# Each expert's matrix product as seven quarter-size products in place of eight

### What is the reference?

```
x = x + attention(layernorm(x))          # x: 4 x 4096 x 1024, 16 heads of 64
u = layernorm(x).reshape(-1, 1024)
g = softmax(u @ gate_w + gate_b);  g = g * (g >= 0.1);  g = g / sum(g)
for e in range(8):
    out = out + g[:, e:e + 1] * (u @ expert_w[e] + expert_b[e])    # expert_w[e]: 1024 x 1024
x = x + out
```

### What was edited?

The 2048 tokens, the 1024 features and the 1024 columns are each halved. An expert is then seven products (`PROD`) of 1024 tokens, 512 features and 512 columns: each names a token operand, one or two blocks of the weight that are added or subtracted, and the one or two quarters of `acc` that its result is added to, with sign. Five token operands are sums or differences of quarters (`SUMS`). They are formed once, since all experts use the same tokens: PE adds the bf16 parts of both quarters with the identity (`identb`, or its negative `nidb`) into `psX`, ACT and DVE split the result again; these 40 units stand between the first product tiles, each two tiles behind. Weight blocks are added by DVE in `est` (`weight_sum`) ahead of the split. The gates' transposes and the bias terms are spread over 16 products, and the output leaves in four quarters.

```diff
+    HT = NT // 2
+    HC = DC // 2
+    HQ = QH // 2
+    NPR = 7
+    NK = NE * NPR
...
+        wgh = [at("wgh%d" % i, 64 * K1 + 8 * K1 * i, [128, HC * TB], BF16) for i in range(2)]
+        wgl = [at("wgl%d" % i, 68 * K1 + 8 * K1 * i, [128, HC * TB], BF16) for i in range(2)]
+        est = [at("est%d" % i, 80 * K1 + 2 * K1 * i, [128, TB]) for i in range(NEST)]
...
+        PROD = (("A11", (0, 1), (1, 1), -1, ((0, 1, 1), (1, 1, 1))),
+                ("A22", (1, 0), (0, 0), -1, ((0, 0, 1), (1, 0, 1))),
+                ("N1", (0, 0), (1, 1), 1, ((0, 0, 1), (1, 1, 1))),
+                ("A21", (0, 0), None, 0, ((1, 0, 1), (1, 1, -1))),
+                ("N2", (0, 0), (0, 1), 1, ((1, 1, 1),)),
+                ("A12", (1, 1), None, 0, ((0, 0, -1), (0, 1, 1))),
+                ("N3", (1, 0), (1, 1), 1, ((0, 0, 1),)))
+        SUMS = (("N1", "A11", "A22", 1), ("N2", "A21", "A11", -1), ("A21", "A21", "A22", 1),
+                ("N3", "A12", "A22", -1), ("A12", "A11", "A12", 1))
+        NU = len(SUMS) * 8
+        ULAG = 2
+        SUM_OF = {"N1": 0, "N2": 1, "A21": 2, "N3": 3, "A12": 4}
...
+        for k in range(NK):
+            for j in range(HC):
+                blocks = [blk for blk in PROD[k % NPR][1:3] if blk is not None]
+                RAW_OF.append(range(len(RAWS), len(RAWS) + len(blocks)))
+                ADDS.append((ADDS[-1] if ADDS else 0) + len(blocks) - 1)
+                RAWS += [(k // NPR, blk, j, len(RAW_OF) - 1) for blk in blocks]
...
+            def weight_block(r):
+                ei, (i, h), j, n = RAWS[r]
+                if r >= NEST:
+                    e.wait_ge(vEw, RAWS[r - NEST][3] + 1)
+                c = i * HC + j
+                e.dma_start(est[r % NEST][:, :], we[ei, c * 128:(c + 1) * 128, h * TB:(h + 1) * TB]).then_inc(dE[r % NEST], 16)
...
+            def product_tile(k, t):
+                n = k * HT + t
+                name = PROD[k % NPR][0]
                 out = psP[(n // 2) % 2][:, (n % 2) * 512:(n % 2 + 1) * 512]
                 if n >= 4:
                     e.wait_ge(vY, n - 3)
                 else:
                     e.wait_ge(vX, NT - 1 + n // 2)
                 if t == 0:
-                    e.wait_ge(vEw, DC * (ti + 1))
-                if ti == 0:
+                    e.wait_ge(vEw, HC * (k + 1))
+                if k == 0:
                     e.wait_ge(vLo, 2 * (NLN + t + 1))
-                for c in range(DC):
-                    xs = slice(c * QH + t * 128, c * QH + (t + 1) * 128)
-                    ws = slice(c * TB, (c + 1) * TB)
-                    r = mm3(out, xh2[:, xs], xl2[:, xs], weh[sl][:, ws], wel[sl][:, ws], c == 0, c == DC - 1)
+                if k == 1 and t == 0:
+                    e.wait_ge(vLo, 2 * (NLN + NT))
+                if k < NPR and name in SUM_OF and t % 4 == 0:
+                    e.wait_ge(vC, 8 * SUM_OF[name] + t + 4)
+                for j in range(HC):
+                    ws = slice(j * TB, (j + 1) * TB)
+                    r = mm3(out, part(0, name, j, t * 128, 128), part(1, name, j, t * 128, 128),
+                            wgh[k % 2][:, ws], wgl[k % 2][:, ws], j == 0, j == HC - 1)
                 r.then_inc(tY, 1)
...
+            def sum_unit(r):
+                _, a, b, sign, u, j = unit(r)
+                if r >= 2:
+                    e.wait_ge(vC, r - 1)
+                else:
+                    e.wait_ge(vLo, 2 * (NLN + NT))
+                if r == 8:
+                    e.wait_ge(vS, 2)
+                out = psX[:, (r % 2) * 512:(r % 2 + 1) * 512]
+                e.matmul(out, identb[:, :], part(0, a, j, u * TB, TB), start=True, stop=False)
+                e.matmul(out, identb[:, :], part(1, a, j, u * TB, TB), start=False, stop=False)
+                w = identb if sign > 0 else nidb
+                e.matmul(out, w[:, :], part(0, b, j, u * TB, TB), start=False, stop=False)
+                e.matmul(out, w[:, :], part(1, b, j, u * TB, TB), start=False, stop=True).then_inc(tC, 1)
...
+            for n in range(2, NK * HT):
+                k, t = divmod(n, HT)
+                product_tile(k, t)
+                if n < NU + ULAG:
+                    sum_unit(n - ULAG)
...
+            def sum_upper(r):
+                name, _, _, _, u, j = unit(r)
+                a.wait_ge(tC, r + 1)
+                if r == 0:
+                    a.wait_ge(tPj, NT)
+                if r == 24:
+                    a.wait_ge(vBk, 2)
+                a.copy(part(0, name, j, u * TB, TB), psX[:, (r % 2) * 512:(r % 2 + 1) * 512]).then_inc(aC, 1)
...
+            def gates_signed():
+                v.drain()
+                v.tensor_single_scalar(ns_all[:, :], s_all[:, :], -1.0, ALU.mult)
+                v.tensor_single_scalar(nidb[:, :], identb[:, :], -1.0, ALU.mult).then_inc(vS, 1)
+                v.drain()
...
-            def add_expert_bias(h, t):
-                n = h * NT + t
-                o = acc[:, t * D + h * TB:t * D + (h + 1) * TB]
-                v.wait_ge(tBe, n + 1)
-                v.drain()
-                v.tensor_tensor(o, o, psE[:, :], ALU.add).then_inc(vBe, 1)
...
+            def weight_sum(k, j):
+                raws = RAW_OF[k * HC + j]
+                if len(raws) == 2:
+                    for r in raws:
+                        v.wait_ge(dE[r % NEST], 16 * (r // NEST + 1))
+                    a, b = (est[r % NEST][:, :] for r in raws)
+                    v.tensor_tensor(a, a, b, ALU.add if PROD[k % NPR][3] > 0 else ALU.subtract).then_inc(vEa, 1)
+            def weight_lower(k, j):
+                n = k * HC + j
+                ws = slice(j * TB, (j + 1) * TB)
                 v.wait_ge(aEw, n + 1)
-                v.tensor_tensor(wel[sl][:, c * TB:(c + 1) * TB], est[n % NEST][:, :],
-                                weh[sl][:, c * TB:(c + 1) * TB], ALU.subtract).then_inc(vEw, 1)
-            def add_expert(ti, t):
-                ei, h = divmod(ti, 2)
-                n = ti * NT + t
-                o = acc[:, t * D + h * TB:t * D + (h + 1) * TB]
+                v.tensor_tensor(wgl[k % 2][:, ws], est[RAW_OF[n][0] % NEST][:, :], wgh[k % 2][:, ws],
+                                ALU.subtract).then_inc(vEw, 1)
+            def add_product(k, t):
+                ei, m = divmod(k, NPR)
+                n = k * HT + t
                 v.wait_ge(tY, n + 1)
-                v.scalar_tensor_tensor(o, psP[(n // 2) % 2][:, (n % 2) * 512:(n % 2 + 1) * 512],
-                                       s_all[:, t * NE + ei:t * NE + ei + 1], o,
-                                       ALU.mult, ALU.add).then_inc(vY, 1)
+                for i, h, sign in PROD[m][4]:
+                    g = i * HT + t
+                    o = acc[:, g * D + h * TB:g * D + (h + 1) * TB]
+                    s = (s_all if sign > 0 else ns_all)[:, g * NE + ei:g * NE + ei + 1]
+                    r = v.scalar_tensor_tensor(o, psP[(n // 2) % 2][:, (n % 2) * 512:(n % 2 + 1) * 512],
+                                               s, o, ALU.mult, ALU.add)
+                r.then_inc(vY, 1)
+            def sum_lower(r):
+                name, _, _, _, u, j = unit(r)
+                v.wait_ge(aC, r + 1)
+                v.tensor_tensor(part(1, name, j, u * TB, TB), psX[:, (r % 2) * 512:(r % 2 + 1) * 512],
+                                part(0, name, j, u * TB, TB), ALU.subtract).then_inc(vC, 1)
...
+            gates_signed()
+            for n in range(NK * HT):
+                k, t = divmod(n, HT)
+                add_product(k, t)
+                if n == 2:
                     bias_lower()
-                if ti in (2, 3):
-                    add_expert_bias(ti - 2, t)
-                if ti + 1 < NTASK and t < DC:
-                    expert_weight(ti + 1, t)
+                if ULAG <= n < NU + ULAG:
+                    sum_lower(n - ULAG)
+                if 1 <= k < NK - 1:
+                    if t < HC:
+                        weight_sum(k + 1, t)
+                    if 1 <= t <= HC:
+                        weight_lower(k + 1, t - 1)
+                if NPR <= k < NPR + NT and t == 6:
+                    add_expert_bias(k - NPR)
+                if NPR - 1 <= k < NPR - 1 + NT and t == 7:
+                    gate_parts(k - NPR + 1)
...
```

More of the change, by code:

```diff
@@ L27, in build_program @@
     NS = NB * NCH
-    NTASK = NE * 2
+    HT = NT // 2
[3 more added lines that the diff above has]
+    NK = NE * NPR
     NOST = 4
@@ L121, in build_program @@
         bpk = at("bpk", 200 * K1, [128, D], BF16)
[L122 to L129, removed]
+        wgh = [at("wgh%d" % i, 64 * K1 + 8 * K1 * i, [128, HC * TB], BF16) for i in range(2)]
+        wgl = [at("wgl%d" % i, 68 * K1 + 8 * K1 * i, [128, HC * TB], BF16) for i in range(2)]
+        est = [at("est%d" % i, 80 * K1 + 2 * K1 * i, [128, TB]) for i in range(NEST)]
+        bek = at("bek", 88 * K1, [128, D], BF16)
+        s128 = [at("s128%d" % i, 90 * K1 + 256 * i, [128, 128], BF16) for i in range(2)]
```

(224 more changed lines are left out.)

### What did one profiled run look like?

One profiled execution on the slowest core, in us unless ns is written; L12 is line 12 of the kernel. 1 busy time (PEld: TensorE's weight loads), 2 busy tenths in 40 slices (PEclk: granted clock), 3 DMA queues, 4 the chain that ended last, 5 costly groups with the idle time before them and its releaser, 6 DMA issues.

```text
span 3974.9 us, 97838 instructions; the slowest of 8 cores (3958.9 to 3974.9 us)
## 1 busy us (share of the span) xinstructions
PE 3911.5 (98%) x42448; PEld 2172.0 (55%) x42448; DVE 1904.0 (48%) x2274; ACT 1392.1 (35%) x1620; POOL 0.2 (0%) x4
## 2 busy tenths in 40 slices
PE   7999999999999999999999999999999999999999
PEld 3444444446767666666666665554444444444444
DVE  5322223217878788878888886442232221122211
ACT  3211111116777777777777774110000000000000
POOL 0000000000000000000000000000000000000000
PEclk9999999999999999999999999999999999999999
DMA  6222223312010201101010011010000100001011
GB/s 192 69 70 77 70 66 79 85 54 58 8 50 11 58 22 47 48 21 56 13 53 8 8 51 62 4 34 22 22 22 30 30 27 22 22 30 30 19 53 51
DMA packets 121321, 174.27 MB, mean 44 GB/s; under 512 B 16938, under 2 KB 84650, under 8 KB 120004
## 3 DMA queue, kind: packets, MB, share of 16 engines
q1 hardware_dynamic: 120900, 168.01, 14.6%
HBM read 117.65 MB, written 50.33 MB: 42 GB/s over the span
## 4 chain that ended last, share of the span: by engine, by line
PE 98%; issue 1%; DVE 0%; ACT 0%; DVEq 0%; DMA 0%; ACTq 0%
PE psS L496 18%; PE psP L408 13%; PE psP L410 13%; PE psP L409 13%; PE psO L518 7%; PE psG L408 7%; PE psG L409 7%; PE psG L410 7%; PE psO L522 6%; PE psO L520 6%; PE psT L420 1%; PE psS L531 0%; PE psX L580 0%; PE psE L611 0%; PE psP L566 0%
## 5 line engine op out<-in xcount | busy, mean ns | idle before, releaser
L890 DVE TENSOR_TENSOR pl<-pb 128x1024 bf16<-128x1024 f32 x1024 | 1196.2, 1221 | 276.9 <-ACT pb L708 273.1
L708 ACT ACTIVATE pb<-psS,negs 128x1024 f32<-128x1024 f32 x1024 | 1086.8, 1114 | 390.7 <-PE psS L496 386.4
L518 PEld LDWEIGHTS psO<-vb,pb 128*128 128x128 bf16 x8192 | 744.7, 98 | 145.8 <-issue 145.8
L518 PE MATMUL psO<-vb,pb 128*128 128x65 bf16 x8192 | 788.3, 193 | 7.1 <-issue 7.1
L522 PE MATMUL psO<-vb,pl 128*128 128x65 bf16 x8192 | 784.3, 194 | 8.9 <-issue 8.9
L520 PE MATMUL psO<-vb,pb 128*128 128x64 bf16 x8192 | 785.4, 192 | 3.0 <-issue 3.0
L410 PE MATMUL psP<-weh,xl 128*128 128x512 bf16 x2048 | 776.2, 379 | 0.0
L409 PE MATMUL psP<-wel,xh 128*128 128x512 bf16 x2048 | 776.2, 379 | 0.0
L408 PE MATMUL psP<-weh,xh 128*128 128x512 bf16 x2048 | 776.2, 379 | 0.0
L520 PEld LDWEIGHTS psO<-vb,pb 128*128 128x128 bf16 x8192 | 749.8, 97 | 5.4 <-issue 5.0
L522 PEld LDWEIGHTS psO<-vb,pl 128*128 128x128 bf16 x8192 | 749.4, 97 | 5.5 <-issue 5.5
(11 more groups left out here) (113 smaller groups left out, 2631.0 us busy)
## 6 DMA issues: line engine op xcount, KB each, us to landing
est<-we SPq DMA_DIRECT2D x128, 256.0 KB, 2.6
Kd<-ost SPq DMA_DIRECT2D x64, 256.0 KB, 2.7
Vd<-ost SPq DMA_DIRECT2D x64, 256.0 KB, 2.3
xst<-xin SPq DMA_DIRECT2D x28, 512.0 KB, 5.2
kb<-Kd SPq DMA_DIRECT2D x7, 2048.0 KB, 10.6
vb<-Vd SPq DMA_DIRECT2D x7, 2048.0 KB, 19.3
Qd<-ost SPq DMA_DIRECT2D x32, 256.0 KB, 2.5
qb<-Qd SPq DMA_DIRECT2D x32, 256.0 KB, 3.0
```

Source lines behind the costliest of these rows:

```text
L518: e.matmul(psO[bank][:, col:col + 65], ph(b, s, t), v[:, o + 64:o + 129], start=(c == 0 and col == 0), stop=False)
L708: a.activation(pb[n % NPB].bitcast(F32)[:, :], psS[place[n % NCH]][:, :], AF.Exp, bias=negs[:, 0:1], scale=0.125).then_inc(aE, 1)
L890: v.tensor_tensor(pl[b][:, :], pb[b].bitcast(F32)[:, :], pb[b][:, 1:2048:2], ALU.subtract).then_inc(vP, 1)
```

### How fast was the old version?

| | before |
|---|---|
| device time, median of 3 runs | 3979.23 us (3978.63 to 3979.83) |
| profiled execution: device time / span | 3976.41 us / 3974.9 us |
| spans of the 8 cores | 3958.9 to 3974.9 us |
| busy: PE / DVE / ACT | 3911.5 / 1904.0 / 1392.1 us |
| expert matmuls (`psP<-weh`, `wel`) | 3 x 2048, first at 2635.5 us, last at 3971.3 us |

### What was predicted before the run?

PE's matmul count was taken to bound the expert stage as long as DVE keeps up. 131 us saved, less 3 us of stalls and 3 us at the start, gave about 125 us: 3854 us, range 3844 to 3876 us.

### Faster or slower?

Faster: a run takes 2.4% less time than it did.

| | before | after |
|---|---|---|
| undisturbed runs | 3976.06 to 3979.83 us | 3885.62 and 3886.45 us |
| ratio, 95% interval | | 0.9755 (0.9712 to 0.9798) |
| profiled execution: device time / span | 3976.41 / 3974.9 us | 3885.62 / 3884.1 us |
| first to last expert matmul (starts) | 2635.5 to 3971.3 us | 2633.2 to 3880.4 us |

Three of the five runs after and one of the five before, in which the cores of one die showed a lower granted clock and the time was 3931.81 to 4387.99 us (before: 4176.31 us), are left out here, in the ratios and in all that follows.

What follows compares the result with a forecast made beforehand.

Steps and rivals of the forecast that it cites:

- PE bounds the stage, and the net is 131 us: Expert stage: PE is always busy; 768 fewer matmuls save 165 us, sum units add 34 us, net 131 us less.
- DVE fits on average: Expert stage: DVE's additions, lower halves and weight sums take 105 us per expert, within PE's 144 us.
- The third and fourth weight chunk wait for transfers, DVE lags by several us, and the four `psP` places cover it: Two-block products: transfers of 2.6 us or slightly more delay DVE; `psP` about covers it, at most 1 us stall per expert.
- Biases and gate transposes keep their count: PE's expert stage: as many bias and gate-transpose operations as before, with no time entered for them in the sum.
- 3 us at the start: Start of experts: gate chain holds DVE about 6 us before its first addition, first sum units wait; 3 us lost.
- The strongest way to the slower side: DVE overruns `psP` by 5 us in 40 two-block products: 200 us come back, 4048 us; slower overall had chance 0.04.

### Why was the prediction right on the work and wrong in its sum?

The main cause of the measured outcome: seven products in place of eight take 768 matmuls off PE, which bounds the expert stage, and the sums put 160 back. That is 608 x 0.215 us = 131 us less work. Only 93 us arrived, since PE waited 23.2 us, in ten places, for the gate parts (each token tile's gates, split into bf16 parts for the bias product), which DVE forms last in its queue of a product, and lost about 7 us more at a lower clock behind four of these waits. With only the gate parts formed three tiles earlier, the kernel took 3858 to 3859 us instead of 3886 us, and the wait was gone. With only the weight sums spread over more tiles, so that a transfer has a tile more to land, it took 3856 to 3857 us. With both edits it took 3851.6 and 3854.2 us, some 123 us less than the kernel before in the same comparison (3972.6 to 3977.0 us).

**PE bounds the stage, and the net is 131 us: right.** The matmuls are 5376 as counted and still 465 in 100 us where nothing waits. With both of these edits together the expert matmuls run from 2637.3 to 3849.0 us, 1211.7 us against 1335.8 us before: 124.1 us less. What lacks of 131 us, 6.7 us, is about what the start costs: waits of 2.2, 1.7 and 1.2 us, and a clock of 0.91 for 20 us there, 1.8 us.

**DVE fits on average: right.** A product addition took 744 ns, a weight sum 686 ns, and DVE was busy for 69 of 100 us in the middle of the stage.

**The third and fourth weight chunk wait for transfers, DVE lags by several us, and the four `psP` places cover it: right, for what those places guard.** DVE waited 196.5 us for transfers, and PE waited 1.2 us for a place in `psP`, once, at the start. The forecast allowed at most 1 us per expert and put 3 us into its sum without a working of its own; the waits for weight halves, which come of the same lag, were 2.0 us.

**"Biases and gate transposes keep their count": here the forecast failed.** It counted their work and put their wait at nothing, without a reason; the wait cost 23.2 us and the lower clock behind it about 7 us. Of the 16 gate transposes PE issues one behind tile 0 of a product, and it needs parts that DVE forms behind tile 7 of the product before. That leaves one tile, 2.58 us, where the product additions leave three tiles and more. At one such place, 2846 us into the span, DVE was 3.5 us late, and PE stood 2.93 us. The forecast had the lag of several us; it compared it with a wait that leaves three tiles, not with the narrowest of the waits that tie PE to DVE.

**3 us at the start: right for the two waits it named, too small for the start as a whole.** PE waited 1.2 us for the first addition and 1.7 us for the first sum unit; 2.2 us for a transpose and 1.8 us by the lower clock were not foreseen.

**The strongest way to the slower side**, DVE overrunning the four places by 5 us in each of the 40 two-block products, did not happen: those waits total 1.2 us.

The whole account: in the changed kernel the stage is 1247.2 us long, 42.2 us more than 1335.8 - 130.8 us. The waits listed (23.2 + 2.2 + 2.0 + 1.7 + 1.2 us, 18 in all) and the clock (7.0 + 1.8 us) are 39.1 us. Most of the other 3 us is likely what the list leaves out of each wait: at 2846 us two starts lie 3.30 us apart (2845.54 and 2848.84 us), 3.08 us more than 0.215 us, while the list has 2.93 us, since it counts from the end of the matmul. By an estimate from this one place, 0.15 us in each of 18 waits is 2.7 us. Not shown is why the clock fell behind some waits and not behind others.

### What carries over to other kernels?

When an engine that was idle for most of the time gets more work, list every wait that the bounding engine has on it, with the time that lies between the producer's place in its queue and the consumer's; the smallest of these decides, not the best-buffered one. A cheap item at the end of an in-order queue inherits all the lateness of the items ahead, transfers included. Moving it up the queue (3858 to 3859 us instead of 3886 us), or using the transfers a tile later so that DVE does not wait for them (3856 to 3857 us), each gave back nearly all of what the wait had cost here.

### What did the runs show of the hardware?

A wait of some 3 us cost PE more than its length, about 1.8 us more each time that the clock fell (0.91 over 20 us). Behind the wait of 2.93 us PE ran five matmuls 0.215 us apart and then eight of them about 0.43 us apart, which is the lower level of the clock (1.2 instead of 2.4 GHz), before it was back at 0.215 us. It was not so behind every wait: of the ten waits for gate parts, the four of 2.84 to 3.27 us were followed by a fall, and the six of 0.69 to 2.32 us were not. Length alone does not decide it: at the start of the experts, a wait of 2.2 us was followed by a fall as well.

The Trainium skill, "TensorE: Matmul & The Clock Gate", section "Wait — 56ns, not 53.3ns?", gives 426.7 ns cold and 215.7 ns warm from start to start for 512 columns; the trace agrees, with 0.43 and 0.215 us.

DVE's queue keeps its order: at 2846.78 us it still had to add tile 7 before the gate parts, although nothing in them depends on it. The Trainium skill, "PSUM — Partial Sum Buffer", section "Engine vs sequencer instructions", says that VectorE's queue is strictly first in, first out; the trace agrees, with the gate parts formed at 2848.42 us, when DVE was through with that work.
